# One-hots and counts signalled by halves of a group, and the node steps of a block spread over one more group

## What was changed

The one-hots of a group are made and signalled in two halves of two tiles (one `mvc` operation for each half where there was one for four tiles), and TensorE's counts wait for their half. DVE's `rest` and `res` of a block move from the end of slot 2 to the middle of slot 3, behind the one-hots; `node_moments` moves behind the sum's `add`, the windows and the feature split; ACT's `mid` moves from the start to the end of slot 3, DVE's `lo` to the start of slot 4. `READY` goes from 3 to 4, which `plan` uses for the source rows and for the slot in which a bank of sums is evicted. `ROOM` and the constants of `EXTRAS` change no size: no group has a third half, and the room stays 36 matmuls.

```diff
-READY = 3
+READY = 4
...
+ROOM = [FILL, FILL, FILL]
...
+EXTRA_FROM, EXTRA_EACH, EXTRAS = 24, 3, 0
...
 def counted_in():
+    halves = [(v, h) for v in range(GROUPS) for h in range(2)]
+    found = []
     for u in range(GROUPS):
...
+        extra = EXTRA_FROM <= u < EXTRA_FROM + EXTRAS * EXTRA_EACH and (u - EXTRA_FROM) % EXTRA_EACH == 0
+        found.append(halves[:2 + extra])
+        del halves[:2 + extra]
     return found
...
-        def node_act_begin(act, u):
-            for q in at_slot(u, 3):
-                node_mid(act, q)
...
         def node_act_end(act, u):
+            for q in at_slot(u, 3):
+                node_mid(act, q)
             for q in at_slot(u, 2):
                 node_hi(act, q)
...
         def node_dve_begin(dve, u):
+            for q in at_slot(u, 4):
+                node_lo(dve, q)
+
+        def node_dve_early(dve, u):
             for q in at_slot(u, 3):
-                node_lo(dve, q)
-
-        def node_dve_hots(dve, u):
+                node_rest(dve, q)
+                node_res(dve, q)
+
+        def node_dve_late(dve, u):
             for q in at_slot(u, 1):
                 node_moments(dve, q)
 
         def node_dve_end(dve, u):
-            for q in at_slot(u, 2):
-                node_rest(dve, q)
-                node_res(dve, q)
             for q in at_slot(u, 1):
                 node_norm(dve, q)
...
+            def counts(v, h):
...
+                pe.wait_ge(ob_done, 2 * v + h + 1)
+                pe.wait_ge(mvc_done, 2 * v + h + 1)
+                for j in (2 * h, 2 * h + 1):
...
-            def one_hots(v):
-                k = v % 2
+            def one_hots(v, h):
+                k, tiles = v % 2, range(2 * h, 2 * h + 2)
                 if v >= 2:
-                    dve.wait_ge(a_done, GROUP * (v - 1))
-                for j in range(GROUP):
+                    dve.wait_ge(a_done, GROUP * (v - 1) - 1 + h)
+                for j in tiles:
...
-                nc.vector.tensor_tensor(mvc[:, k, :, :],
-                                        iota_ps[:, 0:BLOCKS].unsqueeze(1).to_broadcast([P, GROUP, BLOCKS]),
+                t = v * GROUP + 2 * h
+                nc.vector.tensor_tensor(mvc[:, k, 2 * h:2 * h + 2, :],
+                                        iota_ps[:, 0:BLOCKS].unsqueeze(1).to_broadcast([P, 2, BLOCKS]),
...
-                for j in range(GROUP):
+                for j in tiles:
...
                 if u + 1 < GROUPS:
-                    for v in COUNTED[u + 1][:1]:
-                        one_hots(v)
-                node_dve_hots(dve, u)
+                    for v, h in COUNTED[u + 1][:2]:
+                        one_hots(v, h)
+                node_dve_early(dve, u)
                 if 0 < u < GROUPS - 1:
                     add(u - 1)
...
+                node_dve_late(dve, u)
...
                 evict(dve, u)
                 node_dve_end(dve, u)
...
             for u in range(GROUPS):
-                base = [load_bases(act, v * GROUP, GROUP) for v in COUNTED[u]]
-                node_act_begin(act, u)
-                for v in COUNTED[u][:1]:
-                    copy_counts(v, (0, 1), base[0])
+                bases_of = {(v, h): load_bases(act, v * GROUP + 2 * h, 2) for v, h in COUNTED[u]}
+                for v, h in COUNTED[u][:1]:
+                    copy_counts(v, h, bases_of[v, h])
```

More of the change, by code:

```diff
@@ L87 @@
 LATER = 4
-EXTRA_FROM, EXTRA_EACH, EXTRAS = 8, 4, 0
+ROOM = [FILL, FILL, FILL]
+EXTRA_FROM, EXTRA_EACH, EXTRAS = 24, 3, 0
 def counted_in():
-    found, at = [], 0
+    halves = [(v, h) for v in range(GROUPS) for h in range(2)]
+    found = []
     for u in range(GROUPS):
-        n = 2 if u >= EXTRA_FROM and (u - EXTRA_FROM) % EXTRA_EACH == 0 and u < EXTRA_FROM + EXTRAS * EXTRA_EACH else 1
-        found.append(list(range(at, min(at + n, GROUPS))))
-        at = min(at + n, GROUPS)
+        extra = EXTRA_FROM <= u < EXTRA_FROM + EXTRAS * EXTRA_EACH and (u - EXTRA_FROM) % EXTRA_EACH == 0
+        found.append(halves[:2 + extra])
+        del halves[:2 + extra]
     return found
 COUNTED = counted_in()
-COUNT_SLOT = {v: u for u, vs in enumerate(COUNTED) for v in vs}
+COUNT_SLOT = {v: u for u, halves in enumerate(COUNTED) for v, _ in halves}
 HOLD_FROM = COUNT_SLOT[GROUPS - 1] + 1
@@ L115, in plan @@
     for u in range(GROUPS):
-        room = FILL
+        room = ROOM[len(COUNTED[u])]
         held = sorted(((d, b) for d, b in left if d // ZONES in HELD and u >= HOLD_FROM
@@ L902, in sums @@
                 mm.then_inc(p_done, 1)
[L904 to L911, removed]
+            def counts(v, h):
+                own = [ob[:, v % 2, j, :] for j in range(GROUP - 1)] + [ob_last[:, v % BUFS, :]]
+                ahead = [ob_last[:, (v - 1) % BUFS, :]] + own[:-1]
+                pe.wait_ge(ob_done, 2 * v + h + 1)
+                pe.wait_ge(mvc_done, 2 * v + h + 1)
+                for j in (2 * h, 2 * h + 1):
+                    t = v * GROUP + j
                     if t >= 2:
@@ L914, in counts @@
                     pe.wait_ge(mv_done, t + 1)
-                    nc.tensor.matmul(psA[j % 2], own[j], mv[:, u % 2, j, :], start=True, stop=False,
+                    nc.tensor.matmul(psA[j % 2], own[j], mv[:, v % 2, j, :], start=True, stop=False,
                                      skip_group_check=True).then_inc(mv_used, 1)
                     nc.tensor.matmul(psA[j % 2].rearrange("p (a w) -> p a w", w=CWIN)[:, :, 0], ahead[j],
-                                     mvc[:, u % 2, j, :], start=False, stop=True, skip_group_check=True)\
+                                     mvc[:, v % 2, j, :], start=False, stop=True, skip_group_check=True)\
                         .then_inc(a_done, 1)
@@ L938, in edges_pe @@
             for u in range(GROUPS):
-                for v in COUNTED[u][:1]:
-                    counts(v, (0, 1))
+                for v, h in COUNTED[u][:1]:
+                    counts(v, h)
                 if u:
                     sums(u - 1)
-                for v in COUNTED[u][:1]:
-                    counts(v, (2, 3))
+                for v, h in COUNTED[u][1:2]:
+                    counts(v, h)
                 node_pe_counts(pe, u)
-                for v in COUNTED[u][1:]:
-                    counts(v, (0, 1))
-                    counts(v, (2, 3))
+                for v, h in COUNTED[u][2:]:
+                    counts(v, h)
                 if u + 1 < GROUPS:
@@ L978, in one_hots @@
                 ins.then_inc(ob_done, 1)
-                nc.vector.tensor_tensor(mvc[:, k, :, :],
-                                        iota_ps[:, 0:BLOCKS].unsqueeze(1).to_broadcast([P, GROUP, BLOCKS]),
-                                        c_key[:, v * GROUP:(v + 1) * GROUP].unsqueeze(2)
-                                        .to_broadcast([P, GROUP, BLOCKS]), ALU.is_equal).then_inc(mvc_done, 1)
-                for j in range(GROUP):
+                t = v * GROUP + 2 * h
+                nc.vector.tensor_tensor(mvc[:, k, 2 * h:2 * h + 2, :],
+                                        iota_ps[:, 0:BLOCKS].unsqueeze(1).to_broadcast([P, 2, BLOCKS]),
+                                        c_key[:, t:t + 2].unsqueeze(2).to_broadcast([P, 2, BLOCKS]),
+                                        ALU.is_equal).then_inc(mvc_done, 1)
+                for j in tiles:
                     t = v * GROUP + j
@@ L1009, in edges_dve @@
             pieces = norms_dve(dve)
-            for v in COUNTED[0]:
-                one_hots(v)
+            for v, h in COUNTED[0]:
+                one_hots(v, h)
             windows(0)
@@ L1039, in edges_dve, with copy_counts @@
                     pieces[u]()
+                node_dve_late(dve, u)
+                if u + 1 < GROUPS:
+                    for v, h in COUNTED[u + 1][2:]:
+                        one_hots(v, h)
                 evict(dve, u)
                 node_dve_end(dve, u)
-                if u + 1 < GROUPS:
-                    for v in COUNTED[u + 1][1:]:
-                        one_hots(v)
             add(GROUPS - 1)
         def edges_act(act):
-            def copy_counts(u, of, base):
-                for j in of:
-                    t = u * GROUP + j
+            def copy_counts(v, h, base):
+                for j in (2 * h, 2 * h + 1):
+                    t = v * GROUP + j
                     act.wait_ge(a_done, t + 1)
@@ L1053, in copy_counts @@
                         act.wait_ge(copied, t)
-                    nc.scalar.copy(AT[:, :, bass.ds(base[j], CWIN)],
+                    nc.scalar.copy(AT[:, :, bass.ds(base[j % 2], CWIN)],
                                    psA[j % 2].rearrange("p (a w) -> p a w", w=CWIN)).then_inc(copied, 1)
             for u in range(GROUPS):
-                base = [load_bases(act, v * GROUP, GROUP) for v in COUNTED[u]]
-                node_act_begin(act, u)
-                for v in COUNTED[u][:1]:
-                    copy_counts(v, (0, 1), base[0])
```

(5 more changed lines are left out.)

## What the kernel has to compute

```python
# layer 0
e = (edge_feat @ We1 + be1) @ We2 + be2
msg = relu(e + x[src])
pooled = segment_sum(msg, dst, num_segments=3125)
h = (1.0 + eps) * x + pooled
h = relu(bn1(h @ Wm1 + bm1)) @ Wm2 + bm2
x = layernorm(x + bn2(h))
# layer 1
out1 = x @ W1.T + b1
aggr = segment_sum(x[src], dst, num_segments=3125)
x = layernorm(x + out1 + (aggr @ W2.T + b2))
```

## Where the time went without the edit

| | |
|---|---|
| median of 3 runs | 572.98 us (572.82 to 574.79) |
| the profiled execution's own time | 573.99 us |
| its span | 572.2 us |
| mean granted TensorE clock | 0.864 |
| PE busy | 492.5 us (86%) |
| DVE busy | 441.5 us (77%) |
| POOL busy | 395.6 us (69%) |
| ACT busy | 328.2 us (57%) |
| chain that ended last | POOL 40%, PE 32%, issue 16%, DVE 5%, ACT 3% |

### Profiler output for the unedited kernel

The page is one execution under the profiler, slowest core; times in us unless marked ns, Lnnn a source line. Parts: engine busy times, 40 slices in busy tenths (PEclk is TensorE's granted clock), DMA queues, the critical chain, the costliest instruction groups (busy, mean ns, idle before and its releaser), DMA issues.

```text
span 572.2 us, 14423 instructions
## 1 busy us (share of the span) xinstructions
PE 492.5 (86%) x4288; PEld 396.0 (69%) x4288; DVE 441.5 (77%) x1717; ACT 328.2 (57%) x817; POOL 395.6 (69%) x423
## 2 busy tenths in 40 slices
PE   1189999999999798988979998988989998989994
PEld 0056777777778566866766776866867877867894
DVE  4599777868877979787887788788878797887462
ACT  1177657656665666566655666556656556555353
POOL 6777777777777777777777777777777777775000
PEclk9999999975558787789987798869978889889797
DMA  7623333233323233333332333233332333331022
GB/s 237 172 74 83 85 81 91 74 93 87 87 77 91 75 84 92 86 80 88 84 90 74 94 84 82 77 86 83 86 87 75 87 85 82 84 82 46 1 58 58
DMA packets 74336, 48.98 MB, mean 86 GB/s; under 512 B 53474, under 2 KB 67229, under 8 KB 74125
## 3 DMA queue, kind: packets, MB, share of 16 engines
q0 software_dynamic: 13312, 27.23, 17.0%
q1 hardware_dynamic: 60941, 20.77, 14.8%
HBM read 36.12 MB, written 1.60 MB: 66 GB/s over the span
## 4 chain that ended last, share of the span: by engine, by line
POOL 40%; PE 32%; issue 16%; DVE 5%; ACT 3%; DMA 2%; SPq 1%; DVEq 0%; ACTq 0%
POOL work L808 34%; PE ps L843 12%; PE ps L900 7%; POOL AT L808 6%; PE ps L915 5%; PE ps L887 2%; ACT AT L1054 2%; PE ps L604 2%; PE ps L622 1%; PE ps L667 1%; DMA bases<-in_first 1%; DVE work L987 1%; DVE work L977 1%; DVE work L1021 1%; PE ps L918 1%
## 5 line engine op out<-in xcount | busy, mean ns | idle before, releaser
L808 POOL DMA_INDIRECT work<-in_x,idx x336 | 318.5, 948 | 103.6 <-issue 100.9
L1054 ACT CAST AT<-ps 128x350 f32 x416 | 197.0, 473 | 83.3 <-PE ps L918 44.5
L915 PE MATMUL ps<-work 128*128 128x350 f16 x416 | 141.1, 379 | 30.2 <-ACT AT L1054 14.7
L987 DVE TENSOR_SCALAR work<-ps,work 128x350 f16<-128x350 f16 x416 | 136.1, 387 | 1.6 <-issue 1.6
L900 PE MATMUL ps<-work 128*128 128x39 f32 x672 | 111.3, 323 | 5.1 <-issue 4.6
L900 PEld LDWEIGHTS ps<-work 128*128 128x128 f32 x672 | 103.6, 235 | 16.2 <-issue 11.9
L843 PE MATMUL ps<-AT 128*128 128x128 bf16 (+1 forms) x1575 | 113.0, 233 | 0.4 <-DVE AT L695 0.4
L915 PEld LDWEIGHTS ps<-work 128*128 128x128 f16 x416 | 55.3, 133 | 75.5 <-ACT AT L1054 36.4
L843 PEld LDWEIGHTS ps<-AT 128*128 128x128 f16 (+1 forms) x1575 | 104.3, 106 | 0.8 <-DVE AT L695 0.6
L808 POOL DMA_INDIRECT AT<-in_x,idx x80 | 76.0, 950 | 24.4 <-issue 23.5
L977 DVE TENSOR_SCALAR work<-ps,work 128x128 f16<-128x128 f16 x416 | 88.2, 273 | 4.9 <-issue 4.9
(11 more groups left out here) (122 smaller groups left out, 471.4 us busy)
## 6 DMA issues: line engine op xcount, KB each, us to landing
work<-work SPq DMA_DIRECT2D x312, 32.0 KB
work<-in_x,idx POOLq DMA_INDIRECT x336, 2.4
work<-in_efT SPq DMA_DIRECT2D x52, 64.0 KB
hT<-in_xT SPq DMA_DIRECT2D x1, 1600.0 KB, 11.4
xb<-in_x SPq DMA_DIRECT2D x25, 64.0 KB
out<-work SPq DMA_DIRECT2D x6, 256.0 KB
AT<-in_x,idx POOLq DMA_INDIRECT x80
AT<-in_rows SPq DMA_DIRECT2D x1, 512.0 KB, 4.1
```

The lines of the kernel that those rows point to most:

```text
L808: pool.indirect_dma_start(gathered_tile(u, j)[0:n, :], None, x, bass.IndirectOffsetOnAxis(idx[0:n, t:t + 1], 0))\
L915: nc.tensor.matmul(psA[j % 2], own[j], mv[:, u % 2, j, :], start=True, stop=False, skip_group_check=True).then_inc(mv_used, 1)
L987: nc.vector.tensor_scalar(mv[:, k, j, :], iota_ps[:, 0:CCOLS], m_key[:, t:t + 1], None, ALU.is_equal).then_inc(mv_done, 1)
L1054: nc.scalar.copy(AT[:, :, bass.ds(base[j], CWIN)], psA[j % 2].rearrange("p (a w) -> p a w", w=CWIN)).then_inc(copied, 1)
```

## A guess before measuring

The prediction took the gathers to bound most of the loop; 573.0 us less 1.7 us at the loop's end plus 1.0 us for products left behind it gave 572.3 us, within 569.4 to 576.0 us.

## On the chip

New time over old: 1.0269, so slower.

The kernel became slower: 588.87 us median (586.21 to 590.95, 4 runs) against 572.90 us, a ratio of 1.0269 (95% interval 1.0221 to 1.0317). The profiled execution has a span of 584.3 us against 572.2 us, 12.1 us more.

What follows compares the result with a forecast made beforehand.

Steps and rivals of the forecast that it cites:

- the gathers set the pace of the loop: Through most of the loop, 416 gathers at about 1.25 us make 520 us, which the change does not touch.
- the second small one-hot operation on DVE: In each group it fits as well: from 400 to 500 us DVE is busy 80.23 of 100 us.
- The gain forecast for the end of the loop: Behind the last gather, DVE's 2.34 us wait before `rest` goes; at most 1.9 us can be won, 1.7 us taken.
- The products behind the loop: After the loop, about 6 more pairs are left at 0.17 us each, 1.0 us, between none and 20.
- Shorter waits become idle time: Inside a group, shorter DVE or PE waits mostly turn idle; gains can only come behind the last gather.
- The strongest way to the slower side: Later eviction blocks both banks in the last groups; 30 pairs move behind the loop, 5.1 us, giving 576.4 us.

## Review

### Why the prediction was wrong

**The cause.** ACT's one register load of four bases in a group became two loads of two, back to back ahead of the group's first copy. With the load put back alone the changed kernel took 574.03 us (ratio to the kernel before 0.9998, interval 0.9976 to 1.0019); with only the load cut in two, the old kernel took 586.36 to 591.86 us in three runs (ratio 1.0251, interval 1.0197 to 1.0304), against 1.0269 for the whole change. It is shown in both directions: taking the second load out of the new kernel removes the loss, and putting it into the old one makes it.

**The step that failed.** The prediction held that the gathers set the pace of the loop, 416 of them for 520 us, and that the change does not touch them. That was true of the old kernel. It then went over what the change adds and counted only what shows as busy: the second small one-hot operation on DVE. The call in the diff that reads the bases into ACT's registers stood in its sum at nothing, without a reason. One load of 0.308 us became two of 0.493 us, 0.68 us more in each of 104 groups, 71 us in all by that product. The span grew by 12.1 us; most of the 71 us went into time that ACT and TensorE had to spare. What was left sufficed to keep the loop behind the gathers. In the old kernel DVE's sum of group 40 started 7.3 us after the group's last gather had ended, and that of group 70 1.6 us after it: the loop had caught up. In the changed kernel it was 5.9 us at group 40, 5.1 us at group 70 and 9.4 us at group 80, DVE never waited for gathered rows, and gathers in turn had to wait for free buffers: the last one ended 7.6 us later.

**Why so small a thing reached the end.** TensorE's counts have two PSUM buffers, so the third tile of a group waits until ACT has copied the first, and the fourth until it has copied the second. At one turn in the chain of the changed kernel ACT ran its last node operation, then both loads, then two copies. The node operation (`hi`, a cast to bf16) ended at 406.57 us and the first copy began at 407.49 us, where the changed kernel with one load has 0.23 us between the same two operations. TensorE's message sums and the free gather buffers follow behind; POOL's wait for TensorE's sums rose from 1.2 to 11.2 us and only 77 gathers went out from 400 to 500 us in place of 81. With the load cut in two in the old kernel, but the second one behind relu and a cast, the loss was 0.35% in place of 2.5% at the same 0.49 us a load: most of the cost lies in the place and not in the sum of the loads.

**The gain forecast for the end of the loop.** The prediction took 1.7 us off because DVE's wait of 2.34 us before `rest` (the rows less their `hi` part) in the last slots would go when `rest` moves a group later. The wait went, but not the time. With the node steps moved and `READY` 4, and nothing else, the last DVE sums started 4.11 us after the end of the last gather, against 4.28 us before (one trace each): DVE then stood 2.01 us waiting for TensorE's message sums. That kernel took 1.0024 of the old time, about 1.4 us more (interval 0 to 2.8 us), as much as its 8 more pairs behind the loop cost by themselves. Only with the one-hots in halves as well, and the register load whole, did the distance fall to 2.21 us. That kernel took the same time as the old one (ratio 0.9998), near the 572.3 us forecast against 573.0 us; but the step from moving `rest` to 1.7 us is not borne out.

**The products behind the loop.** The prediction had about 6 more products of pairs of blocks left for after the loop, 1.0 us; it was 8 pairs, 1.43 us. This term held, within its range of none to 20 pairs.

**Shorter waits become idle time.** This held too. With one register load the changed kernel was 4.9 us ahead of the old one at group 40 and 1.2 us behind it at group 80, and DVE waited 35.9 us for gathered rows in place of 17.4 us.

**The strongest way to the slower side** was named as banks of sums blocked by the later eviction, with 30 pairs left for after the loop and 576.4 us. Pairs did move, but 8 and not 30: 1.43 of the 12.1 us are pairs, and the rest is another mechanism.

**The clock is not the cause.** The mean granted TensorE clock of the profiled execution fell from 0.864 to 0.789, and PE's busy time rose from 492.5 to 505.8 us for the same 4288 matmuls. But an execution of the changed kernel with one load took 574.07 us at a clock of 0.790, and one of the old kernel with two loads took 586.36 us at 0.867. The time goes with the loads and not with the mean clock.

**Nor the other edits.** It is not the one-hots in halves, which stand in the changed kernel with one load (574.03 us), nor the node steps a group later with the plan, which alone took 576.06 us (ratio 1.0024, interval 1.0000 to 1.0048).

**Left open.** `READY` 4 alone (a block's rows count as due a group later), without the new order of the node steps, took 577.81 us (ratio 1.0062), about 2 us more than its 8 pairs explain. There too DVE never waited for gathered rows and the last DVE sums started 3.7 us later; what in the loop holds them back is not shown. Nor is it shown how the halves shorten the end of the loop, as they were not run by themselves.

### To carry to other kernels

Price every call in a diff that emits instructions, register loads too: they appear in no busy time, only as ACTq or DVEq in the chain and under their own line. When a loop stands at the pace of one engine, ask of each addition on another engine which hand-over it lies in; ahead of the copy that frees a PSUM buffer, one register load cut into two back-to-back ones cost 2.5%, and with the second of them behind longer operations 0.35%. A gap whose named releaser had finished earlier is to be read in the chain. And a wait that goes is a gain only if no other wait ends just behind it: moving `rest` took 2.34 us of waiting away from DVE and, by one trace each, only 0.17 us off the end of the loop.

### What the runs showed of the hardware

A register load of two words from SBUF took longer on ACT (0.493 us median) than one of four words (0.308 us), whether the two stood back to back or apart (0.493 us in both kernels). So cutting a load in two took more than three times the time (0.986 us against 0.308 us). The size alone does not order them: in the same old kernel DVE's loads of one word took 0.306 us.

```profile
L957 DVEq TENSOR_LOAD <-bases x104: 302/306/388, 33.4 to 528.8; - x104
```

Why the load of two words is the slow one is not shown.

The Trainium skill, page "Runtime: NRT & Kernel Launch", section "Instruction fetch mechanics", puts TENSOR_LOAD at about 200 ns a register even in bulk; the page speaks of loads from HBM, and no run here times one. Carried over to the loads here it would make four registers slower than two. The traces, for loads from SBUF, show the reverse, and for these the measurement decides.

A load can run while earlier ACT operations are still under way: the one behind relu and a cast left no idle time on ACT at 408.82 us, and the one behind a copy of 0.27 us left 0.41 us at 519.48 us.
